# Adding the bias of C by an accumulating DMA instead of a matmul, and normalizing the row for D on ScalarE

### What does this kernel compute?

```python
def layer(x, W_alpha_w, W_alpha_b, W_B_w, W_B_b, W_C_w, W_C_b, D_param, ln_w, ln_b):
    residual = x
    xn = layernorm(x, ln_w, ln_b)
    alpha = sigmoid(einsum('btd,nd->btn', xn, W_alpha_w) + W_alpha_b)
    u = einsum('btd,nd->btn', xn, W_B_w) + W_B_b
    h_all = diag_scan(alpha, u)            # h[t] = alpha[t] * h[t-1] + u[t]
    return einsum('btn,dn->btd', h_all, W_C_w) + W_C_b + D_param * residual

x = x + norm(layer(norm(x), ...))          # norm: (x - mean) / sqrt(var + 1e-5)
xh = norm(x) @ hadamard(512)
xq = quantize_4_bit_per_row(xh)
x = x + norm(einsum('bsi,oi->bso', xq, ternary(weight)))
```

### What does the change do?

The matmul that starts `YY` with the bias is gone, and the first product by C starts the bank. ScalarE gets an operation of 128x512 per tile: it normalizes `xt` by both norms at once (scale `rs[1]`, bias `nb_r`) into `dx`. GpSimd multiplies that by D in place, in beat t6 instead of t2, and after every second tile issues a DMA that adds the bias to two tiles of `dx` (its source is one row of bias per partition, read twice). VectorE then adds `dx` to `YY` with the constant scale `Gp`; it no longer computes `er`, and computes `nb_r` in the place of `gr`. The eight set-up operations that split the bias into bfloat16 parts and six other small ones of set-up go.

```diff
             def beat(k0, s):                                    # VectorE
...
                 if live(k0, t10):
                     wait(dve, Y_done, k0 + t10 + 1)
-                    wait(dve, dx_done, k0 + t10 + 1)
-                    wait(dve, gr_done, k0 + t10 + 1)
-                    nc.vector.scalar_tensor_tensor(out=YY[t10 % 2][:, :], in0=YY[t10 % 2][:, :], scalar=gr[:, t10 % SS, :],
+                    wait(dve, biased[t10 // 2 % 2], 16 * (t10 // 4) + 16)
+                    nc.vector.scalar_tensor_tensor(out=YY[t10 % 2][:, :], in0=YY[t10 % 2][:, :], scalar=Gp,
                                                    in1=dx[:, t10 % DXS, :], op0=ALU.mult, op1=ALU.add).then_inc(yev_done, 1)
-                if live(k0, t10):
-                    wait(dve, gr_done, k0 + t10 + 1)
-                    nc.vector.tensor_scalar(er[:, t10 % SS, :], gr[:, t10 % SS, :], EGp, gr[:, t10 % SS, :],
-                                            ALU.mult, ALU.mult).then_inc(er_done, 1)
...
-                    wait(dve, er_done, k0 + t10 + 1)
-                    nc.vector.tensor_scalar(ve_y[:, t10 % SS, :], mv_y[:, t10 % SS, 1:2], er[:, t10 % SS, :], None,
+                    nc.vector.tensor_scalar(ve_y[:, t10 % SS, :], mv_y[:, t10 % SS, 1:2], EPS, None,
                                             ALU.add).then_inc(ty_done, 1)
...
-                    nc.vector.tensor_scalar(gr[:, t9 % SS, :], rs[:, t9 % SS, 0:1], rs[:, t9 % SS, 1:2], Gp,
-                                            ALU.mult, ALU.mult).then_inc(gr_done, 1)
+                    nc.vector.tensor_scalar(nb_r[:, t4 % SS, :], mv_x[:, t4 % SS, 0:1], rs[:, t4 % SS, 1:2], -1.0,
+                                            ALU.mult, ALU.mult).then_inc(nbr_done, 1)
...
             def project_states(k0, n):                          # TensorE
...
-                    nc.tensor.matmul(YY[n % 2][:, :], ones16[:, :], bC16[:, :], start=True, stop=False)
                     for c in range(C):
...
                             last = nc.tensor.matmul(YY[n % 2][:, :], hT[:, par, hh, c, i * P:(i + 1) * P], WCT[:, wh, c, :],
-                                                    start=False, stop=c == C - 1 and hh == 1)
+                                                    start=c == 0 and hh == 0 and wh == 0, stop=c == C - 1 and hh == 1)
...
             def beat(k0, s):                                    # ScalarE
...
                 if live(k0, t1):
                     wait(act, nbx_done, k0 + t1 + 1)
                     wait(act, lo1_done, k0 + t1 - 1)
-                    wait(act, dx_done, k0 + t1 - 1)
...
+                if live(k0, t5):
+                    wait(act, nbr_done, k0 + t5 + 1)
+                    wait(act, yev_done, k0 + t5 - DXS + 1)
+                    nc.scalar.activation(dx[:, t5 % DXS, :], xt[:, t5 % XS, :], ACT.Identity, bias=nb_r[:, t5 % SS, :],
+                                         scale=rs[:, t5 % SS, 1:2]).then_inc(rx_done, 1)
                 if live(k0, t10):
                     wait(act, shy_done, k0 + t10 + 1)
...
             def beat(k0, s):                                    # GpSimd
...
-                if live(k0, t2):
-                    wait(pool, n1_done, k0 + t2 + 1)
-                    wait(pool, yev_done, k0 + t2 - DXS + 1)
-                    nc.gpsimd.tensor_tensor(dx[:, t2 % DXS, :], n1[:, t2 % 2, :], Dbc[:, :], ALU.mult).then_inc(dx_done, 1)
+                if live(k0, t6):
+                    wait(pool, rx_done, k0 + t6 + 1)
+                    nc.gpsimd.tensor_tensor(dx[:, t6 % DXS, :], dx[:, t6 % DXS, :], Dbc[:, :], ALU.mult).then_inc(dx_done, 1)
+                if live(k0, t6) and t6 % 2 == 1:
+
+                    wait(pool, dx_done, k0 + t6 + 1)
+                    if t6 == 1:
+                        pool.wait_ge(wc_loaded, 2 * 16)
+                    pair = dx[:, t6 % DXS - 1:t6 % DXS + 1, :]
+                    pool.dma_start(pair, bCb.rearrange("p (a d) -> p a d", a=1).broadcast_to([P, 2, DM]),
+                                   accum_op=ALU.add).then_inc(biased[t6 // 2 % 2], 16)
```

More of the change, by code:

```diff
@@ L32 @@
 ROUND = 1.5 * 2.0 ** 23
-BIAS_FLOOR = 2.0 ** -60
 TINY = 1e-30
@@ L96, in gated_scan_ternary_block @@
         q16 = sb("q16", [P, 2, DM], F16)
-        bC16 = sb("bC16", [P, DM], BF16)
-        ones16 = sb("ones16", [P, P], BF16)
         qT = sb("qT", [P, 2, DM], F16)
@@ L116, in gated_scan_ternary_block @@
         nb_x = sb("nb_x", [P, SS, 1])
+        nb_r = sb("nb_r", [P, SS, 1])
         ssz = sb("ssz", [P, SS, 1])
-        gr = sb("gr", [P, SS, 1])
-        er = sb("er", [P, SS, 1])
         amx = sb("amx", [P, SS, 1])
@@ L135, in gated_scan_ternary_block @@
         one = sb("one", [P, 8])
-        top, gtop, ginv, Gp, btop, iGp, EGp = [one[:, n:n + 1] for n in range(7)]
-        b_left, b_part = ob[:, 3, :], ob[:, 2, :]
-        b_half = sb("b_half", [P, DM], BF16)
+        top, gtop, ginv, Gp = [one[:, n:n + 1] for n in range(4)]
         TB, AL, UU, XH, YY0, YY1, FF0, FF1 = [bank(n) for n in ("TB", "AL", "UU", "XH", "YY0", "YY1", "FF0", "FF1")]
@@ L153, in gated_scan_ternary_block @@
         wb_loaded = [sem(f"wb_loaded{j}") for j in range(C)]
+        biased = [sem(f"biased{n}") for n in range(2)]
         n_turned = [sem(f"n_turned{n}") for n in range(2)]
@@ L158, in gated_scan_ternary_block @@
          w_turned, w_hi, w_lo, wlb_done, sums_done, norms_done, top_done, wc_hi, bnx_done, aggx_done, tx_done,
-         pows_done, nbx_done, er_done, gr_done, n1_done, hi1_done, lo1_done, AL_done, U_done,
+         pows_done, nbx_done, nbr_done, rx_done, n1_done, hi1_done, lo1_done, AL_done, U_done,
          sig_done, uev_done, scan_done, hhi_done, hlo_done, dx_done, Y_done, yev_done, bny_done, aggy_done,
@@ L165, in gated_scan_ternary_block @@
             "wl_done", "w_scaled", "w_turned", "w_hi", "w_lo", "wlb_done", "sums_done", "norms_done", "top_done",
-            "wc_hi", "bnx_done", "aggx_done", "tx_done", "pows_done", "nbx_done", "er_done", "gr_done",
+            "wc_hi", "bnx_done", "aggx_done", "tx_done", "pows_done", "nbx_done", "nbr_done", "rx_done",
             "n1_done", "hi1_done", "lo1_done", "AL_done", "U_done", "sig_done", "uev_done", "scan_done",
@@ L204, in _ @@
         def _(dve):
-            dve.wait_ge(memset_done, 6)
+            dve.wait_ge(memset_done, 3)
             count = [0]
@@ L270, in wc_scale @@
                                              apply_absolute_value=True))
-                step(nc.vector.tensor_reduce(btop, bCb[:, :], AX_X, ALU.max, apply_absolute_value=True))
-                step(nc.vector.tensor_scalar(btop, btop, BIAS_FLOOR, None, ALU.mult))
-                step(nc.vector.tensor_scalar(top, top, btop, None, ALU.max))
                 ready["top"] = count[0]
@@ L279, in wc_scale @@
                 step(nc.vector.tensor_scalar(Gp, gtop, 1.0 / W_TOP, None, ALU.mult))
-                step(nc.vector.reciprocal(iGp, Gp))
-                step(nc.vector.tensor_scalar(EGp, iGp, iGp, EPS, ALU.mult, ALU.mult))
                 ready["ginv"] = count[0]
@@ L291, in wc_low @@
                 ready["WC"] = count[0]
[L293 to L305, removed]
             def tern_scales():
@@ L348, in prepare @@
                 elif s == 6:
-                    bias_rows()
                     tern_scales()
@@ L359, in beat @@
             def beat(k0, s):
-                t1, t6, t9, t10, t11, t12, t13, t14, t15 = s - 1, s - 6, s - 9, s - 10, s - 11, s - 12, s - 13, s - 14, s - 15
+                t1, t4, t6, t10, t11, t12, t13, t14, t15 = s - 1, s - 4, s - 6, s - 10, s - 11, s - 12, s - 13, s - 14, s - 15
                 if live(k0, t13):
@@ L435, in beat @@
                     nc.vector.bn_aggr(mv_x[:, s % SS, :], st_x[:, s % SS, :]).then_inc(aggx_done, 1)
-                if live(k0, t9):
-                    wait(dve, pows_done, k0 + t9 + 1)
+                if live(k0, t4):
+                    wait(dve, pows_done, k0 + t4 + 1)
                     if live(k0, t14):
                         wait(dve, bnf_done, k0 + t14 + 1)
-                    nc.vector.tensor_scalar(gr[:, t9 % SS, :], rs[:, t9 % SS, 0:1], rs[:, t9 % SS, 1:2], Gp,
-                                            ALU.mult, ALU.mult).then_inc(gr_done, 1)
+                    nc.vector.tensor_scalar(nb_r[:, t4 % SS, :], mv_x[:, t4 % SS, 0:1], rs[:, t4 % SS, 1:2], -1.0,
+                                            ALU.mult, ALU.mult).then_inc(nbr_done, 1)
                 if live(k0, t14):
-                    if not live(k0, t9):
+                    if not live(k0, t4):
                         wait(dve, bnf_done, k0 + t14 + 1)
@@ L519, in _ @@
             pe.wait_ge(ident_loaded, 16)
-            pe.wait_ge(memset_done, 6)
+            pe.wait_ge(memset_done, 3)
             def prepare(s):
@@ L548, in project_states @@
                     if isinstance(k0, int) and k0 + n == 0:
-                        pe.wait_ge(prep_v, ready["bC"])
+                        pe.wait_ge(prep_v, ready["WC"])
```

(10 more changed lines are left out.)

### What did one profiled run look like?

How to read it: one execution, slowest core, us unless ns; L and a number is a source line. 1 busy time by engine, 2 the same in 40 slices (tenths; PEclk the granted TensorE clock), 3 DMA queues, 4 the chain that set the end, 5 groups by cost and what they waited for, 6 DMA issues and landing times.

```text
span 1320.6 us, 22594 instructions
## 1 busy us (share of the span) xinstructions
PE 1222.9 (93%) x6344; PEld 586.7 (44%) x6344; DVE 1199.3 (91%) x3273; ACT 1020.3 (77%) x1715; POOL 1044.5 (79%) x1198
## 2 busy tenths in 40 slices
PE   2259999999999999999999999999999999999963
PEld 2124444444444444444444444444444444444421
DVE  4475899999999999999999999999999999999886
ACT  4445788888888888888888888888888888888763
POOL 5556888888888888888888888888888888888652
PEclk9979999999999999999999999999999999999986
DMA  7012465665656566666566565656556565655233
GB/s 239 18 33 57 100 138 121 134 123 130 133 123 132 121 136 121 136 122 131 128 127 133 120 135 120 138 121 132 127 126 135 121 133 120 138 121 118 72 80 88
DMA packets 381085, 157.84 MB, mean 120 GB/s; under 512 B 345504, under 2 KB 345632, under 8 KB 380960
## 3 DMA queue, kind: packets, MB, share of 16 engines
q1 hardware_dynamic: 380960, 156.41, 54.7%
HBM read 38.90 MB, written 33.55 MB: 55 GB/s over the span
## 4 chain that ended last, share of the span: by engine, by line
PE 89%; DVE 3%; POOL 3%; issue 2%; DMA 1%; ACT 1%; POOLq 0%; SPq 0%; DVEq 0%; ACTq 0%
PE YY L556 25%; PE UU L538 25%; PE AL L538 25%; PE FF L568 8%; PE XH L592 4%; PE YY L551 2%; POOL xt L781 1%; POOL hf L787 1%; DMA zT<-z 1%; POOL rs L856 1%; DVE hf L379 0%; DMA hf<-in_L_attn_W_alpha_w_dram 0%; ACT n L729 0%; POOL n L848 0%; POOL dx L837 0%
## 5 line engine op out<-in xcount | busy, mean ns | idle before, releaser
L538 PE MATMUL UU<-nT,WBT 128*128 128x512 f16 x1536 | 360.5, 385 | 40.9 <-issue 22.3
L556 PE MATMUL YY<-WCT,hT 128*128 128x512 f16 x1536 | 356.5, 382 | 0.0
L538 PE MATMUL AL<-nT,WaT 128*128 128x512 f16 x1536 | 352.8, 379 | 0.0
L538 PEld LDWEIGHTS UU<-nT,WBT 128*128 128x128 f16 x1536 | 151.7, 99 | 228.0 <-issue 32.1
L837 POOL TENSOR_TENSOR dx<-n,Dbc 128x512 f32<-128x512 f32 x128 | 164.4, 1285 | 98.7 <-DVE YY L397 91.1
L538 PEld LDWEIGHTS AL<-nT,WaT 128*128 128x128 f16 x1536 | 150.5, 98 | 182.3 <-issue 2.1
L556 PEld LDWEIGHTS YY<-WCT,hT 128*128 128x128 f16 x1536 | 151.3, 99 | 169.4 <-issue 5.0
L856 POOL TENSOR_TENSOR rs<-ve,pw 128x4 f32<-128x4 f32 x142 | 144.5, 1018 | 63.0 <-DVE ve L461 59.6
L749 ACT ACTIVATE xt<-xt,t_y 128x512 f32<-128x512 f32 x128 | 92.4, 722 | 99.2 <-DVE t_y L453 99.1
L840 POOL TENSOR_TENSOR hT<-hf,hT 128x512 f16<-128x512 f32 x128 | 148.2, 1158 | 19.9 <-ACT hT L715 19.9
L848 POOL TENSOR_TENSOR n<-n 128x512 f16<-128x512 f32 x128 | 147.9, 1155 | 15.4 <-ACT n L740 15.4
(11 more groups left out here) (137 smaller groups left out, 2156.6 us busy)
## 6 DMA issues: line engine op xcount, KB each, us to landing
xt<-in_L_attn_x_dram SPq DMA_DIRECT2D x128, 256.0 KB, 3.2
out_dram<-ob SPq DMA_DIRECT2D x128, 256.0 KB, 3.3
nT<-n SPq DMA_TRANSPOSE x128, 3.1
zT<-z SPq DMA_TRANSPOSE x128, 3.0
qT<-q SPq DMA_TRANSPOSE x128, 2.4
hf<-in_L_attn_W_alpha_w_dram SPq DMA_DIRECT2D x4, 256.0 KB, 4.7
hf<-in_L_attn_W_B_w_dram SPq DMA_DIRECT2D x4, 256.0 KB, 7.2
WC_raw<-in_L_attn_W_C_w_dram SPq DMA_DIRECT2D x1, 1024.0 KB, 8.1
```

The costliest lines, as they stand in the source:

```text
L538: last = nc.tensor.matmul(bk[:, :], WT[:, wh, c, (a % G) * P:(a % G + 1) * P], nT[:, i_par, nh, c, :], start=p == 0 and c == 0, stop=p == ...
L556: last = nc.tensor.matmul(YY[n % 2][:, :], hT[:, par, hh, c, i * P:(i + 1) * P], WCT[:, wh, c, :], start=False, stop=c == C - 1 and hh == 1)
```

### What were the times without the change?

| | before |
|---|---|
| time, median of 3 runs | 1321.85 us |
| the profiled execution: its own time | 1322.95 us |
| the profiled execution: span in the trace | 1320.6 us |
| PE (TensorE matmul) busy | 1222.9 us, 93% |
| DVE (VectorE) busy | 1199.3 us, 91% |
| POOL (GpSimd) busy | 1044.5 us, 79% |
| ACT (ScalarE) busy | 1020.3 us, 77% |
| chain that ended last, by engine | PE 89%, DVE 3%, POOL 3% |
| packets of the DMA queue, share of 16 engines' span | 54.7% |

### What did the forecast say?

A ScalarE-VectorE loop of 9.13 us, a little above TensorE's 9.08, was expected to set the beat. The gain of 0.17 us x 125 beats = 21 us, plus perhaps 2 us of set-up, gave 1299 us, range 1284 to 1338 us.

### Did it help?

New time over old: 0.9865, so faster.

The kernel after takes 1304.66 us (median of four runs, 1300.78 to 1307.22) against 1321.65 us: a ratio of 0.9865, 95% interval [0.9837, 0.9893], so 1.35% faster. The forecast was 1299 us, range 1284 to 1338 us. The profiled execution is the fastest of the four, 1300.78 us with a span of 1299.0 us.

What follows compares the result with a forecast made beforehand.

Steps and rivals of the forecast that it cites:

- The bias matmul is worth 0.22 us a beat, and TensorE's beat becomes 9.08 us: TensorE, never idle in the full pipeline: dropping the bias matmul shrinks its beat from 9.30 by 0.22 to 9.08 us.
- ScalarE's new pass fills a wait: ScalarE before the shift: an added pass of 0.80 us falls where it waits 0.78 us for t_y.
- A loop of 9.13 us between ScalarE and VectorE sets the beat: From qm to shift's end 4.66 us, on to the next qm 4.64, less 0.19 for er, plus 0.02: 9.13 us.
- VectorE stays just below TensorE once `er`, one of its small operations, is gone: VectorE, 483.9 of 500 us busy: loses er, about 0.19 us net of overlap, and stays just below TensorE.
- GpSimd has 1.3 us free in a beat for the issue: GpSimd idles 1.44 us a beat; a DMA issue every second beat has about 1.3 us before later work comes late.
- The way to a slower kernel that the prediction feared: DMA issue holds GpSimd some 2.5 us; VectorE late, average beat about 9.6 us, time 1360 us; slower given 0.27.
- The transposes have some microseconds of slack against the extra traffic: DMA transposes: some microseconds of slack against the bias DMA's traffic, with the DMA engines 0.60 busy.
- Set-up gives 2 us: Set-up before the pipeline: perhaps 2 us gained from eight operations that go, an estimate no row prices.

### Why was the prediction right, and which steps of it were not?

**The main cause.** TensorE set the beat, and the change took 0.22 us of matmul out of it; that is where the gain comes from. With the bias matmul alone left out, the kernel before took 1299.9 us, 22 us less. The rest of the change without its DMA brings 12.9 us more, down to 1287.0 us. The DMA then takes 17.7 us back, 15.4 of them only because it accumulates: as a plain copy from the same issuer, of the same bytes, at the same place, it gave 1289.3 us. The sum is 1304.7 us.

**The number is partly luck.** The forecast was 1299 us with no cost for the DMA. Without its DMA the kernel took 1287.0 us, so the forecast was 12 us too high for everything else, and the DMA's 17.7 us, which had no term, brought the time to 5.7 us above the forecast.

**The bias matmul is worth 0.22 us a beat, and TensorE's beat becomes 9.08 us: right.** The figure came from the distance of two starts (0.22 us), not from the drawn 0.38 us. Without the DMA every beat is 9.08 us and TensorE is busy for 500.0 of 500 us.

**ScalarE's new pass fills a wait: right.** It takes 0.80 us, sat where ScalarE had waited 0.78 us, and cost nothing.

**A loop of 9.13 us between ScalarE and VectorE sets the beat: wrong.** The loop runs from ScalarE's quantizing pass (`qm`) to its shift of `xt`, and from there over VectorE's passes to the next `qm`. Without the DMA the beat was 9.08 us, and in the kernel after VectorE's beats go down to 8.90 us. The prediction took the 4.64 us from the shift to the next `qm` as work, but VectorE waited for TensorE inside it. In the kernel before, its reduction of XH started just as TensorE's last product into XH ended (908.98 us):

```profile
908.37 0.61 PE L592 MATMUL XH<-S,zT 128*128 128x128 f16 x8
...
909.01 0.69 DVE L363 TENSOR_REDUCE amx<-XH 128x1 f32<-128x512 f32 x1
```

That is 0.75 us behind the start of VectorE's pass before it; in the kernel without the matmul it is 0.67 us, and the addition to YY comes 0.07 us sooner there too. The loop without waits, read in the kernel after, is about 8.9 us: 4.65 us from `qm` to the end of the shift (907.18 to where it would have ended without its wait of 0.22, 911.83), and 4.28 from a shift's end to the next `qm` where VectorE had nothing to wait for (912.05 to 916.33). The error was only 0.05 us a beat, and another loss happened to stand in its place.

**VectorE stays just below TensorE once `er`, one of its small operations, is gone: right, and it matters.** Without the matmul but with the rest of the kernel as before, VectorE holds the beat at 9.12 us and not 9.08, and TensorE's weight loads wait for its scan. In the kernel after VectorE can do a beat in 8.90 us: 0.22 us less, where the prediction had counted 0.19. `er` was not taken out alone.

**GpSimd has 1.3 us free in a beat for the issue: right as a limit; the price was what I lacked.** The plain DMA takes 1.10 us (0.30 of waiting, 0.80 to the next start), fits, and the beat is 9.08 us. Behind the accumulating one the ends of GpSimd's operations also come 0.47 us later, though the starts do not: 1.57 us, over the limit by 0.27, and VectorE's beats alternate between 8.90 and 9.32 us. With nearly no bytes in it (16 of 512 columns) the accumulating DMA cost 5.9 us, the plain one with all its bytes 2.3. The way to a slower kernel that the prediction feared, an issue that holds GpSimd for 2.5 us and a time of 1360 us, did not come about.

**The transposes have some microseconds of slack against the extra traffic: the step that failed.** I gave the traffic no term in the sum. The transpose of q, issued about 1.1 us behind the bias DMA, lands in 5.0 to 6.9 us instead of 2.4, and TensorE has to wait for it from about 6 us on: between 200 and 1150 us of the profiled execution it waits for 9.2 us, and not at all in the kernel before. With 1/32 of the bytes the time was 1292.9 us, so this part cost 11.8 us. Issued five microseconds later, the same DMA hit the transpose of z instead (median 4.4 us, and 3.0 without a DMA) and the time was 1302.9 us. A plain copy of the same bytes beside the small DMA, issued by SyncE, hardly did it (1295.8 us). What the accumulating form does to the DMA engines can be worked out for the full pipeline, 950 us of 16 engines: 17.6% for 13,974 packets is 0.19 us for each 2 KB; plain, 8.4% for 7,488 packets is 0.17 us for each 4 KB (about half the packets for the same bytes). So an accumulated byte holds an engine 2.1 to 2.2 times as long.

The Trainium skill says in "Collectives: The Full Stack", in the section "The bandwidth ceiling: the fold count and why AG ≠ RS ≠ AR", that the adding step of a ring between cores needs two source reads per chunk where a copy needs one, and gives it about half the rate of a copy. That is another setting than a DMA inside one core; the factor of 2.1 to 2.2 here is near it, but that a second read is the reason isn't shown by any run here. The Trainium skill's page "DMA: Bandwidth & Descriptors" says under "Issuing engines are not separate DMA queues" that DMAs of all issuers run interleaved on the same 16 engines; the trace agrees, with a transpose issued by SyncE going from 2.4 to as much as 6.9 us beside a DMA issued by GpSimd.

**Set-up gives 2 us: too low.** At tile 16 the kernel after is 5.9 us ahead (169.6 us against 175.5). Taking out the eight operations that made the matmul's operand, in a kernel already without the matmul, moved tile 16 by 3.6 us (174.9 to 171.3), and the median time by 3.2 us. By which of the other edits the rest came wasn't tried.

Point by point the spans of the two profiled executions differ by 5.9 us up to tile 16, 11.3 us from there to tile 127, and 4.5 us behind it, 21.6 us together; the medians differ by 17.0 us, since the profiled execution of the kernel after was 3.9 us faster than its median and that of the kernel before 1.3 us slower. The kernel after spreads over 6.4 us and the one without its DMA over 0.9; that TensorE's stops, which depend on a collision, make up this spread is my reading and was not tested.

### What carries over to other kernels?

Where one engine sets the beat, price what leaves it by the distance of starts, and then walk every other engine's loop with its waits taken out; a wait that sits in a loop is not work. Price a DMA not only by its issue: ask which other transfers are under way until it lands (5.6 us here) and which of those an engine will wait for, and prefer a plain form to an accumulating one, which here held the DMA engines twice as long. When a collision is found, moving the DMA helps only if the new moment has no transfer with little slack either: five microseconds later gave 1302.9 us in place of 1304.7.

### What did the runs show of the hardware that I had not expected?

- An accumulating DMA of 256 rows of 2 KB held the DMA engines, issued in every second beat, for 17.6% of the time, a plain one from the same issuer for 8.4%, and went out in 2 KB pieces (13,974 packets) where the plain one used half as many (7,488). It took 5.6 us from issue to landing, the plain one 3.5 us.
- Behind an accumulating issue GpSimd's next operations start on time and end about 0.45 us late (1.62 and not 1.16 us, 1.03 and not 0.55, 1.45 and not 1.01), with full or with nearly no bytes alike; behind a plain issue they don't. VectorE waited for one of these ends 35 times between 200 and 1150 us, so they are late for other engines too. Why isn't settled by these runs.
- Two DMAs that each seem to have slack (a transpose of 2.4 us with about 6 us of time) can use it up together: between 780 and 1000 us the transpose issued about 1.1 us behind the accumulating DMA took 5.0 to 6.9 us.
